# A graph layer and a transformer layer on one core: node-chunk order for the candidate gate, narrower scatter rounds, grouped last norm

## The edit

1. Scatter: rounds of 50 nodes instead of 125 (SW); the word that holds a group's first node and rounds is packed anew; the one-column matmul that marked the end of a group, and ScalarE's wait on it, are gone.
2. Candidate gate: tiles in order of node chunk (12 tiles m = chunk, feature). While z comes in, VectorE makes A = h + z h gain + bias and B = gain (1 - z) in place; a tile then needs only A + B n, both operations on GpSimd. Turning back, row norms and statistics of chunk 0 run between the tiles of chunk 1, and so on; the second norm is one ScalarE operation per row tile. GpSimd adds row tiles 0 to 7 for the router, so TensorE sums three pieces instead of ten.
3. SyncE stores x1 and y by chunk and, once the router has chosen, loads the four query weight pieces ahead of the small vectors and the row. The query product starts on each piece as soon as it is split.
4. End: the output bias is added on GpSimd during the last attention; output rows, their statistics and the last norm run in three groups between the output tiles; the first MLP quarter goes chunk by chunk behind them; the residual and the last bias are added between later tiles.

```diff
@@ scatter, TensorE
-                        has = members[:, n % 2, bass.ds(j * GW + q * P, P)]
+                        has = members[:, n % 2, bass.ds(j * GE * SW + q * SW, SW)]
                         for r in range(2):
                             for k in range(KD):
-                                pe.matmul(bank[2][:, k * P:(k + 1) * P],
+                                pe.matmul(bank[2][:, k * SW:(k + 1) * SW],
                                           relu[:, n % 2 * GE + q, r, k * 128:(k + 1) * 128], has,
...
                     mm.then_inc(s_mm, 1)
-                pe.matmul(bank[4][0:P, 0:1], ident16[0:P, 0:P], ones16[:], start=True, stop=True).then_inc(s_group, 1)
@@ candidate gate, TensorE
+            for m in range(KD + 1):
+                candidate(m)
+            turn_new(0)
+            for m in range(KD + 1, 2 * KD):
+                candidate(m)
+            turn_normed(0)
+            turn_normed(1)
+            candidate(2 * KD)
+            turn_normed(2)
+            turn_normed(3)
+            turn_new(1)
+            for m in range(2 * KD + 1, 3 * KD):
+                candidate(m)
+            turn_new(2)
...
+            for j in (None, 8, 9):
+                if j:
+                    pe.wait_ge(ln_tile, j + 1)
+                part = rows(4)[:, j, :] if j else orow0
                 for k in range(KD):
-                    mm = pe.matmul(bank[7][:, k:k + 1], rows(2)[:, j, k * 128:(k + 1) * 128], ones32[:],
-                                   start=(j == 0 and k == 0), stop=(j == NT - 1), skip_group_check=True)
+                    mm = pe.matmul(bank[7][:, k:k + 1], part[:, k * 128:(k + 1) * 128], ones32[:],
+                                   start=(j is None and k == 0), stop=(j == NT - 1), skip_group_check=True)
@@ blend, GpSimd
+            def blend(m):
...
+                pool.wait_ge(f_act, F_TILES["n"][0] + m + 1 + NC)
+                pool.tensor_tensor(n, n, gain, ALU.mult).then_inc(n_mul, 1)
+                pool.wait_ge(n_mul, m + 1)
+                pool.tensor_tensor(kept, kept, n, ALU.add).then_inc(n_new, 1)
...
+            for m in range(KD * NC):
+                blend(m)
+                for j in {5: (1, 2, 3), 10: (4, 5), 11: (6, 7)}.get(m, ()):
+                    gather_sum(j)
@@ blend before, VectorE
-                link(dve.tensor_tensor(d, h, n, ALU.subtract))
-                link(dve.tensor_tensor(d, d, z, ALU.mult))
-                link(dve.tensor_tensor(d, d, n, ALU.add))
-                link(dve.tensor_scalar(d, d, bns[:, 0, bass.ds(i, 1)], bns[:, 1, bass.ds(i, 1)], ALU.mult, ALU.add))
-                dve.tensor_tensor(h, h, d, ALU.add).then_inc(n_new, 1)
@@ A and B, VectorE
+                    link(dve.scalar_tensor_tensor(out=zh, in0=z, scalar=gain, in1=h, op0=ALU.mult, op1=ALU.mult))
+                    link(dve.scalar_tensor_tensor(out=h, in0=zh, scalar=bias, in1=h, op0=ALU.add, op1=ALU.add))
+                    link(dve.tensor_scalar(z, z, minus, gain, ALU.mult, ALU.add))
@@ weights, SyncE
             sp.wait_ge(r_ix, 2)
             ps = sp.value_load(choice[0:1, 0:1], min_val=0, max_val=EXPERTS - 1)
+            load_weights(split_s, split_s + KD, {"s": ps})
...
-            load_weights(split_s, at["cq"], pick)
+            load_weights(split_s + KD, at["cq"], pick)
@@ output bias, GpSimd
+            for j in range(NT):
+                pool.tensor_tensor(rows(5)[:, j, :], rows(5)[:, j, :], rowc, ALU.add).then_inc(y_add, 1)
@@ end, TensorE
-            t_gemm("co", [(of(4), "co")], attention_over(2) + [(w_split, SPLIT_AT["co"])])
-            f_transpose("h2", 3, [(ln_out, 2)])
-            for i in range(4):
-                f_gemm(f"up{i}", [(f"up{i}", 6)], [(f_lo, f_split("h2")), (w_split, SPLIT_AT[f"up{i}"])])
+            for j in range(7):
+                out_tile(j)
+            turn_final(0)
+            turn_final(1)
+            out_tile(7)
+            turn_final(2)
+            turn_final(3)
+            out_tile(8)
+            out_tile(9)
+            pe.wait_ge(w_split, SPLIT_AT["up0"])
+            up_tile(0)
+            up_tile(1)
+            for x in range(KD, 2 * KD):
+                turn_final(x)
...
+            for i in range(1, 4):
+                f_gemm(f"up{i}", [(f"up{i}", 6)], [(w_split, SPLIT_AT[f"up{i}"])])
```

More of the change, by code:

```diff
@@ L48 @@
 GW = GE * P
+SW = 50
+NR = N // SW
 KD = D // 128
@@ L224, in program @@
         ln_tile = sem("ln_tile")
+        ln_shift = sem("ln_shift")
+        xs_out = sem("xs_out")
+        x_tr = sem("x_tr")
+        x_hi = sem("x_hi")
+        x_lo = sem("x_lo")
+        n_mul = sem("n_mul")
+        x_sum = sem("x_sum")
         f_mm = sem("f_mm")
@@ L889, in _ @@
             g0 = F_TILES["n"][0]
[L890 to L899, removed]
@@ new lines, in candidate @@
+            def candidate(m):
+                c, i = m // KD, m % KD
+                n0, w = CH[c]
+                if m < 2:
+                    pe.wait_ge(f_act, g0 + m + 1)
+                else:
+                    pe.wait_ge(n_hr, m - 1)
+                for b, u, xp in ((0, "ihn", 6), (5, "hhn", 3)):
+                    for k in range(KD):
+                        for s, r in ((0, 0), (0, 1), (1, 0)):
+                            mm = pe.matmul(bank[b + m % 2][:, 0:w], slot(u)[:, s, k, i * 128:(i + 1) * 128],
+                                           split(xp)[:, r, k, n0:n0 + w], start=(k == 0 and s == 0 and r == 0),
+                                           stop=(k == KD - 1 and s == 1))
+                mm.then_inc(f_mm, 1)
@@ new lines, in turn_new, with turn_normed @@
+            def turn_new(c):
+                pe.wait_ge(n_new, (c + 1) * KD)
+                for j in range(*X_TILES[c]):
+                    pe.wait_ge(t_ev, t0 + j + 1)
+                    for k in range(KD):
+                        mm = pe.transpose(bank[3 + j % 2][0:P, k * 128:(k + 1) * 128],
+                                          cols(2)[:, k, j * P:(j + 1) * P], ident[:])
+                    mm.then_inc(t_mm, 1)
+            def turn_normed(x):
+                c, k = x // KD, x % KD
+                t_first, t_end = X_TILES[c]
+                pe.wait_ge(xs_out, t_end)
+                if c == 0 and x >= 2:
+                    pe.wait_ge(x_hi, x - 1)
+                elif x == KD:
+                    pe.wait_ge(x_hi, KD)
+                elif x >= KD + 3:
+                    pe.wait_ge(x_hi, x - 2)
+                for j in range(t_first, t_end):
+                    mm = pe.transpose(bank[X_BANK[x]][:, (j - t_first) * P:(j - t_first + 1) * P], standard(j)[:, k, :],
+                                      ident[0:P, 0:P])
+                mm.then_inc(x_tr, 1)
@@ L1138, in _, with out_tile @@
-            for i in range(4):
-                f_gemm(f"up{i}", [(f"up{i}", 6)], [(f_lo, f_split("h2")), (w_split, SPLIT_AT[f"up{i}"])])
+            for s, v in attention_over(2) + [(w_split, SPLIT_AT["co"])]:
+                pe.wait_ge(s, v)
+            def out_tile(j):
+                pe.wait_ge(t_ev, T_TILES["co"][0] + j + 1)
+                for k in range(KD):
+                    for m, (s, r) in enumerate(((0, 0), (0, 1), (1, 0))):
+                        mm = pe.matmul(bank[3 + j % 2][0:P, :], split(4)[:, s, k, j * P:(j + 1) * P],
+                                       slot("co")[:, r, k, :], start=(k == 0 and m == 0), stop=(k == KD - 1 and m == 2))
+                mm.then_inc(t_mm, 1)
@@ new lines, in turn_final @@
+            def turn_final(x):
+                c, k = x // KD, x % KD
+                first, end = X_TILES[c]
+                pe.wait_ge(h_rows, end)
+                if x >= 3:
+                    pe.wait_ge(h_hi, x - 2)
+                for j in range(first, end):
+                    mm = pe.transpose(bank[5 + x % 3][:, (j - first) * P:(j - first + 1) * P],
+                                      final_rows(j)[:, k * 128:(k + 1) * 128], ident[0:P, 0:P])
+                mm.then_inc(h_tr, 1)
@@ new lines, in up_tile @@
+            def up_tile(m):
+                c, i = m // KD, m % KD
+                n0, w = CH[c]
+                pe.wait_ge(f_act, F_TILES["up0"][0] + m + 1)
+                pe.wait_ge(h_lo, (c + 1) * KD)
+                for k in range(KD):
+                    for s, r in ((0, 0), (0, 1), (1, 0)):
+                        mm = pe.matmul(bank[m % 3][:, 0:w], slot("up0")[:, s, k, i * 128:(i + 1) * 128],
+                                       split(6)[:, r, k, n0:n0 + w], start=(k == 0 and s == 0 and r == 0),
+                                       stop=(k == KD - 1 and s == 1))
+                mm.then_inc(f_mm, 1)
@@ new lines, in _ @@
+            for j in range(7):
[12 more added lines that the diff above has]
+                turn_final(x)
+            up_tile(2)
+            up_tile(3)
+            for x in range(2 * KD, 3 * KD):
+                turn_final(x)
@@ L1251, in _ @@
                                        bias=bsum[:, bass.ds(i + b, 1)], scale=1.0 / SG).then_inc(f_act, 1)
```

(220 more changed lines are left out.)

357 lines of the change are left out of this document (185 added, 172 removed).

## What the kernel has to compute

```python
# x [1250, 512]; 20,000 edges, dst sorted; LN is a row norm (mean, variance over 512)
h = LN(x)
m = relu([h[src], edge_attr] @ W1.T + b1) @ W2.T + b2
agg = segment_sum(m, dst)                               # 1250 rows
gi, gh = agg @ W_ih.T + b_ih, h @ W_hh.T + b_hh         # each in r, z, n
r = sigmoid(i_r + h_r); z = sigmoid(i_z + h_z); n = tanh(i_n + r * h_n)
h_new = (1 - z) * n + z * h
x = x + h + gamma * (h_new - run_mean) * rsqrt(run_var + eps) + beta
y = LN(x)
# router: mean of y over the rows -> gelu(128) -> 8 logits -> one spatial, one temporal expert
xn, xt = LN(y) * ns_w + ns_b, LN(y) * nt_w + nt_b
s = spatial expert (8-head attention) of xn
t = xt + temporal expert (causal 8-head attention) of xt
y1 = y + cross attention(s, t) @ cross_out_w.T + cross_out_b
x = x + y1 + (gelu(LN'(y1) @ mlp_w1.T + m1_b) @ mlp_w2.T + m2_b)
```

## The kernel as it stood

| what | us |
|---|---|
| median of 3 runs | 1959.14 (1957.15 to 1960.04) |
| the profiled execution's own time | 1963.68 |
| its span | 1961.8 |
| TensorE, VectorE, GpSimd, ScalarE busy over the span | 1717.7, 1120.2, 992.5, 828.0 |
| stretch 100:392 (edge loop): TensorE busy of 292 | 283.75, granted clock 0.99 |
| same: L849 in one group starts at 213.84 and in the next at 221.27 | 7.43 apart |
| same: GpSimd's gathers (L688) start at 213.88, 215.39, 216.91 | 1.21 each |
| stretch 590:680: TensorE busy (5.87 + 22.86 + 24.55 of 90) | 53.28, clock 0.71, 0.61, 0.54 |
| router's sums over rows (L914), on the chain | 627.34 to 644.58 |
| the router's choice is out, SyncE goes on (L595) | 648.45 |
| stretch 1705:1751: TensorE busy of 46 | 18.49, clock 0.65 |
| on the chain there: L1409 x9; L1846; | 8.46; 5.79 |
| first MLP product (L748) starts | 1750.83 |

### Its profile

One profiled execution on the slowest core, in us unless ns is written; L12 is line 12 of the kernel. 1 busy time (PEld: TensorE's weight loads), 2 busy tenths in 40 slices (PEclk: granted clock), 3 DMA queues, 4 the chain that ended last, 5 costly groups with the idle time before them and its releaser, 6 DMA issues.

```text
span 1961.8 us, 43286 instructions
## 1 busy us (share of the span) xinstructions
PE 1717.7 (88%) x14784; PEld 1134.4 (58%) x14784; DVE 1120.2 (57%) x1836; ACT 828.0 (42%) x1473; POOL 992.5 (51%) x1061
## 2 busy tenths in 40 slices
PE   3799999989995798999999988888889999669998
PEld 2366666635554455667664656664466677335565
DVE  6556666540048456888853557764578887773200
ACT  2233333232110634667664345552266677055300
POOL 5666666461300332888973027772068887584000
PEclk9799999989996599999999999999999999869999
DMA  4566666510000421122111013223021221320000
GB/s 114 140 176 172 176 177 173 136 49 22 22 0 36 175 58 34 35 47 54 45 48 50 20 36 74 60 74 129 26 55 28 55 48 35 117 70 22 0 26 26
DMA packets 79615, 139.26 MB, mean 71 GB/s; under 512 B 31192, under 2 KB 37114, under 8 KB 78695
## 3 DMA queue, kind: packets, MB, share of 16 engines
q1 hardware_dynamic: 40810, 76.66, 15.4%
q0 software_dynamic: 35840, 41.15, 7.9%
q10 hardware_dynamic: 2800, 19.20, 2.6%
HBM read 93.16 MB, written 12.80 MB: 54 GB/s over the span
## 4 chain that ended last, share of the span: by engine, by line
PE 70%; DVE 15%; DMA 5%; issue 4%; ACT 2%; SPq 2%; POOL 1%; DVEq 0%; ACTq 0%; POOLq 0%
PE twin L748 17%; PE twin L1002 8%; PE twin L776 7%; DVE mxs L1716 6%; PE twin L826 6%; PE twin L1030 6%; PE twin L970 5%; PE twin L849 4%; PE twin L832 4%; PE twin L942 3%; PE twin L1095 3%; PE twin L896 3%; DMA pages<-pages 3%; DVE pages L1708 2%; SPq L544 2%
## 5 line engine op out<-in xcount | busy, mean ns | idle before, releaser
L1716 DVE TENSOR_REDUCE mxs<-twin 125x1 f32<-125x500 f32 (+2 forms) x544 | 328.8, 640 | 94.5 <-PE twin L970 93.7
L748 PE MATMUL twin<-pages,slots 128*128 128x500 f16 (+1 forms) x1872 | 344.5, 347 | 29.1 <-DVE pages L1422 6.9
L1002 PE MATMUL twin<-pages 128*125 128x500 f16 (+7 forms) x1312 | 317.4, 340 | 41.7 <-DVE pages L1708 35.5
L748 PEld LDWEIGHTS twin<-pages,slots 128*128 x1872 | 185.4, 99 | 188.5 <-issue 48.1
L717 POOL TENSOR_TENSOR pages<-scratch,pages 125x500 f16<-125x500 f32 (+1 forms) x237 | 265.5, 1127 | 18.3 <-ACT pages L1306 3.8
L688 POOL DMA_INDIRECT pages<-proj_d,turns x160 | 198.8, 1242 | 110.0 <-PE twin L832 58.2
L1422 DVE TENSOR_TENSOR pages<-scratch,pages 128x500 f32 (+1 forms) x156 | 115.9, 751 | 206.4 <-ACT pages L1152 202.9
L715 POOL CAST pages<-scratch 125x500 f16<-125x500 f32 x181 | 108.9, 601 | 241.8 <-ACT scratch L1301 241.7
L668 POOL TENSOR_SCALAR stage<-stage 128x512 f32<-128x512 f32 x113 | 83.2, 737 | 281.7 <-DMA stage<-in_spinT 154.2
L970 PE MATMUL twin<-pages 128*125 128x500 f16 (+3 forms) x624 | 179.1, 346 | 36.7 <-DMA pages<-pages 18.1
L1218 ACT ACTIVATE pages<-twin 125x1024 f16<-125x1024 f32 x80 | 81.9, 1024 | 204.7 <-PE twin L832 204.7
(11 more groups left out here) (200 smaller groups left out, 2721.0 us busy)
## 6 DMA issues: line engine op xcount, KB each, us to landing
pages<-pages SPq DMA_DIRECT2D x144, 156.2 KB, 2.9
pages<-in_eaT SPq DMA_DIRECT2D x40, 250.0 KB, 5.1
stage<-in_m1T SPq DMA_DIRECT2D x16, 256.0 KB, 3.1
stage<-in_m2T SPq DMA_DIRECT2D x16, 256.0 KB, 2.6
pages<-pages SPq DMA_DIRECT2D x12, 317.4 KB
turns<-pages SPq DMA_DIRECT2D x12, 317.4 KB
stage<-in_wihT SPq DMA_DIRECT2D x12, 256.0 KB, 2.7
stage<-in_whhT SPq DMA_DIRECT2D x12, 256.0 KB, 2.7
```

The lines of the kernel that those rows point to most:

```text
L748: mm = pe.matmul(bank[c][:, 0:w], slot(u)[:, s, k, bass.ds(i * 128, 128)], split(xp)[:, r, k, n0:n0 + w], start=(m == 0), stop=(m == len(t ...
L1002: mm = pe.matmul(o, l, r, start=(m == 0), stop=(m == len(todo) - 1), skip_group_check=True)
L1716: dve.tensor_reduce(mxs[:, par, t:t + len(pieces), k0 // 500], b[0:P, 0:len(pieces) * w].rearrange("p (a n) -> p a n", a=len(pieces)), AX. ...
```

## Timing with the edit

Change in run time: -0.86%.

The changed kernel took 1943.18 us (median of 5 runs, 1935.61 to 1949.03) against 1959.14 us before: a ratio of 0.9914, 95% interval 0.9885 to 0.9944. It is faster, by 0.9%, but by 16 us where 81 were forecast, and it lies above the forecast range of 1845 to 1908.

A forecast was written before the change was run, and what follows sets the result against it. TensorE was taken to bound the edge loop (97% busy); later VectorE, router, weight load and GpSimd's splits follow one another. Gains 8 + 20 + 42 = 70 us, or about 100 with faster scatter; between them 1878 us, range 1845 to 1908.

The forecast's parts named there:

- the term of the edge loop: Edge loop, 40 groups of about 7.4 us: narrower scatter gains 8 us, or at most some 40 us if columns set the pace.
- The two other terms: Behind the edge loop: a gain of 20 us between candidate gate and queries, and of 42 us at the end.
- two cases for scatter matmuls: Edge loop: register operation sets the 72 ns, 8 us gained (chance 55); or columns do, at most some 40 us (45).
- a low clock only where TensorE is held back at the candidate tiles: Strongest way to end slower: GpSimd's blends and VectorE's in-order queue hold TensorE, low clock for longer, 1970 us; slower 0.03.
- the 8 us that VectorE's shorter work and the missing marker: Edge loop: without the marker matmul and with shorter VectorE work, 0.2 us a group go, 8 us in all.
- GpSimd's gathers would bound a faster loop: Edge loop, if columns set the pace: four gathers at 1.51 us spacing hold a group at 6.04 us.
- The middle: Last gate matmul to first query matmul, 85 us: normalising between candidate tiles and earlier query weights gain 20 us.
- The router's tail: Behind the candidate tiles: two row tiles and 12 router products instead of 40 remain; router ends near 629 rather than 648.
- The first query product: After the router: query weights land sooner than in 12.26 us, and queries start near 661 instead of 680.7 us.
- The end: Output matmuls to up0: bias rows and passes leave the path, ending near 1735 against 1777, a gain of 42 us.
- The bias and the passes over all rows: End: 10.34 us of bias rows go to GpSimd; 11.79 us of second bias and passes of 8.46 and 5.79 go under matmuls.

## Afterwards

### Why the prediction was wrong

The forecast was 1878 us, within 1845 to 1908; the kernel took 1943.18. The direction was right. The step that failed is the term of the edge loop: it was put at a gain of 8 to 40 us and was a loss of 31. The two other terms were too large by 4 and 13 us.

**The main cause: the narrow scatter cost the edge loop its clock.** The forecast had two cases for scatter matmuls of 50 instead of 125 columns: a gain of 8 us if a register operation sets the pace of each, and of 40 us if columns do. The first was true as to pace: the weight loads of 32 matmuls took 2.3 us at either width. What it left out is the granted clock; it reckoned with a low clock only where TensorE is held back at the candidate tiles. With the narrow matmuls TensorE streams far fewer columns in the same 2.3 us. Its clock, 1.00 from 110 to 370 us before, was 0.83 in eight of the 29 stretches of 10 us from 100 to 390 us and 0.91 in the mean from 100 to 392 us; those 0.83 are a mean of the two levels, 2.4 and 1.2 GHz. Six projections took 2.30 us in such a stretch instead of 1.46. The loop ended 31 us later (430.57 against 399.67), in place of 8 to 40 earlier. With the narrow scatter alone put into the kernel before, it took 1991.28 us instead of 1958.68. With TensorE streaming 125 columns again in the changed kernel, 75 of them into results that nobody reads, it took 1916.03 us instead of 1943.18, with the clock back at 0.99 and the loop over at 403.97 us: 27 of the 31 us. Of the 8 us that VectorE's shorter work and the missing marker (the one-column matmul at the end of a group) were to bring, no run shows any: with rounds of 125 nodes on every engine and the marker gone, the loop still ended 7.7 us later than before; the register operation took 64 ns instead of 55 and the 32 matmuls 2.24 us instead of 2.06.

The Trainium skill, page "TensorE: Matmul & The Clock Gate", section "What's actually happening", describes a gate that is released by activity and closes without it. The traces agree that the clock follows what TensorE does, but its busy time in the profile does not tell the two cases apart: that was 280 of 292 us after the change, at a clock of 0.91, and 281 with 125 columns streamed, at 0.99.

**The register was found but underrated.** The address of the 0/1 matrix comes from a register. The forecast saw the register operation of 55 ns beside each matmul and priced only the pace. With the address fixed, which holds where each group has one round, the changed kernel took 1865.50 us, and with 125 nodes and a fixed address 1875.28 us against 1916.85 with a register. Matmuls of 125 columns then start 55 ns apart and those of 50 columns 25 ns, where a register makes it 70 (2.24 and 2.23 us for 32) at either width. The Trainium skill, the same page "TensorE: Matmul & The Clock Gate", section "Wait — 56ns, not 53.3ns?", has columns over 2.4 GHz and about 2.5 ns more, and a floor of about 25 ns however few the columns: by that rule an estimate of 54.6 and 25 ns. The traces agree, with 55.5 and 25.4. The other 0.7 us a group lay between the last scatter matmuls and the next projection, 0.94 us with registers and 0.23 without. The width of 50, then, costs 27 us with registers. With fixed addresses it gains 10 us by the medians and 7 by the ratios to the kernel before (0.9526 and 0.9563), whose intervals overlap by 0.0007; TensorE then waits for gathered rows.

**That GpSimd's gathers would bound a faster loop** at 6.04 us a group was about right: with 50 columns and a fixed address groups followed 6.2 us apart (39 in the 242 us from 98.4 to 340.6), and TensorE waited for gathered rows. With 125 columns they followed 6.4 us apart, and there TensorE itself was busy 99.5 of 100 us.

**The middle, forecast 20 us, gave 16.** Between the first candidate product and the first attention the kernel went from 175.4 to 159.2 us. The router's tail shrank as forecast: its last product of 8 matmuls started 79.9 us behind the first candidate product instead of 100.1. The first query product started 118.4 us behind it instead of 135.9, 2 us later than forecast. TensorE still had 0.66 and 0.50 of its clock from 630 to 665 and from 665 to 695 us, where row norms, router and normalised tiles leave it busy for only 37 of 65 us; what that clock cost was not tried.

**The end, forecast 42 us, gave 29.** The bias and the passes over all rows did leave the path. But they were counted as free once they lay between matmuls. The residual and last bias, 20 additions of 1.26 and 1.31 us in the mean, lay on VectorE from 1741 to 1785 us, when it also owed TensorE the low parts of each tile: from 1760 to 1788 us it was busy 26.1 of 28 us, TensorE 23.3. Without 19 of the additions the ratio to the kernel before was 0.9866 instead of 0.9914, 9.4 us less, and the stretch from the first output product to the second MLP product was 8.2 us shorter in the trace; that is most of the missing 13. GpSimd was busy 26 of the 28 us as well, splitting weights. The Trainium skill, page "SBUF — State Buffer", section "SBUF: two separate sides", has a VectorE operation on two SBUF operands and a GpSimd operation that reads SBUF exclude each other from a shared port pair; these additions have two such operands, but no run here took GpSimd away from them.

Sum by what was measured: 31 - 16 - 29, and -1 in the attentions, make -15 us in the traces, and -16 in the medians. With -8 us for the loop, the other two terms as measured would have given 1906, just inside the range.

### What to carry to other kernels

Before a matmul is made narrower, see what sets its pace: behind a register address fewer columns saved nothing here and cost 27 us, by the clock of the matmuls around them. A fixed address, for the case that really occurs, was worth 42 us with wide rounds and 78 with narrow ones, more than any reordering in this change. Work moved off the path is free only on an engine that has time there, beside what it owes to others in the same stretch.

### What the runs showed of the hardware

- TensorE can be over 95% busy in the profile and at half clock for part of the time: 9.59 of 10 us busy at a granted clock of 0.83. The clock column tells it, and over a long stretch the count of matmuls (1982 instead of 2197 in 292 us); the busy column doesn't.
- Less busy is not the same as a lower clock: with the fixed address and 50 columns TensorE was busy only 89 of 100 us and its clock stayed at 1.00.
- A register address costs twice: 70 instead of 55 ns for a matmul of 125 columns, and 0.94 instead of 0.23 us from the first count matmul to the next projection.
- The register operation itself took 55 ns before and 64 ns after the change, at both widths, and the 32 scatter matmuls went with it, from 2.06 to 2.23 us.
